# Causal masks behind the exponential on GpSimd, a third parts buffer, and denominators spread into the preceding attention

**Profile.** One profiled execution on the slowest core, in us unless ns is written; L12 is line 12 of the kernel. 1 busy time (PEld: TensorE's weight loads), 2 busy tenths in 40 slices (PEclk: granted clock), 3 DMA queues, 4 the chain that ended last, 5 costly groups with the idle time before them and its releaser, 6 DMA issues. The chain is left out here.

```text
span 4338.4 us, 56901 instructions
## 1 busy us (share of the span) xinstructions
PE 3648.8 (84%) x21744; PEld 1812.5 (42%) x21744; DVE 2135.0 (49%) x3744; ACT 2435.6 (56%) x3791; POOL 365.2 (8%) x218
## 2 busy tenths in 40 slices
PE   3877888888888878887888888888888778599999
PEld 2223333333343334333433333333333333388888
DVE  4431567356644575357536653556255756432121
ACT  1888853885377636874587448754785233222322
POOL 1000000010000000000000000000000000023332
PEclk8999999999899989999999999999999888789999
DMA  5435322732253325432541244324532122221111
GB/s 115 97 80 101 70 53 58 142 60 59 51 124 69 71 60 108 79 71 60 105 88 44 58 104 93 69 50 87 114 71 53 23 52 50 90 66 53 53 56 40
DMA packets 185181, 319.75 MB, mean 74 GB/s; under 512 B 28142, under 2 KB 62191, under 8 KB 183792
## 3 DMA queue, kind: packets, MB, share of 16 engines
q1 hardware_dynamic: 175952, 289.35, 30.8%
q0 software_dynamic: 8960, 26.75, 2.0%
HBM read 214.43 MB, written 102.37 MB: 73 GB/s over the span
## 5 line engine op out<-in xcount | busy, mean ns | idle before, releaser
L873 ACT ACTIVATE prob<-slot 128x1024 f32<-128x1024 f32 (+2 forms) x1280 | 1190.2, 939 | 1184.5 <-PE slot L773 657.4
L884 ACT ACTIVATE slot<-slot 128x1024 f32<-128x1024 f32 x1024 | 1045.9, 1022 | 80.3 <-PE slot L781 80.1
L769 PE MATMUL slot<-turned 99*128 99x512 bf16 (+6 forms) x3072 | 829.4, 344 | 236.9 <-DVE maxes L1125 60.9
L1125 DVE TENSOR_REDUCE maxes<-slot 128x1 f32<-128x768 f32 (+7 forms) x768 | 707.9, 954 | 339.8 <-PE slot L798 336.5
L781 PE MATMUL slot<-plain 96*128 96x512 bf16 x2048 | 620.4, 394 | 126.2 <-ACT slot L884 69.6
L813 PE MATMUL o_bank<-prob,vs 128*17 128x512 f32 (+3 forms) x6144 | 687.1, 522 | 10.2 <-DVE o_sb L1147 5.3
L769 PEld LDWEIGHTS slot<-turned 96*128 96x128 bf16 (+1 forms) x3072 | 281.2, 101 | 691.2 <-issue 168.3
L795 PE MATMUL slot<-turned 96*128 96x512 bf16 (+3 forms) x1536 | 411.7, 347 | 151.5 <-DVE maxes L1125 79.2
L773 PE MATMUL slot<-mask_sb,idb 128*128 128x128 bf16 x2048 | 403.7, 225 | 0.0
L915 POOL TENSOR_TENSOR tmp<-tmp,table_sb 128x1024 f32<-128x1024 f32 x64 | 159.2, 2488 | 2438.5 <-ACT tmp L856 1378.8
L781 PEld LDWEIGHTS slot<-plain 96*128 96x128 bf16 x2048 | 149.0, 99 | 449.4 <-ACT slot L884 187.6
(11 more groups left out here) (155 smaller groups left out, 3363.8 us busy)
## 6 DMA issues: line engine op xcount, KB each, us to landing
head_parts<-parts SPq DMA_DIRECT2D x288, 256.0 KB
turned<-head_parts SPq DMA_DIRECT2D x448, 128.0 KB, 8.3
plain<-head_parts SPq DMA_DIRECT2D x224, 128.0 KB, 7.0
turned<-head_parts SPq DMA_DIRECT2D x64, 384.0 KB, 6.1
turned<-head_parts SPq DMA_DIRECT2D x64, 256.0 KB, 6.6
plain<-head_parts SPq DMA_DIRECT2D x32, 384.0 KB, 4.5
xs<-in_x SPq DMA_DIRECT2D x9, 1024.0 KB, 17.8
plain<-head_parts SPq DMA_DIRECT2D x32, 256.0 KB, 5.3
```

The lines of the kernel that those rows point to most:

```text
L769: last = nc.tensor.matmul(dst, head(turned, g % 2, 1, j, rows_)[:, kb * P:(kb + 1) * P], head(turned, g % 2, 0, j, rows_)[:, lo:lo + w], s ...
L873: nc.scalar.activation(dst.rearrange("p (h n) -> p h n", h=heads)[:, :, 0:w], slot[:].rearrange("p (h n) -> p h n", h=heads)[:, :, 0:w], A ...
L884: nc.scalar.activation(slot[:], slot[:], ACT.Exp, scale=SCALE, accum_out=sums[:, qb, h:h + 1]).then_inc(drained(item), 1)
L1125: nc.vector.reduce_max(maxes[:].rearrange("p (j t) -> p j t", t=TT)[:, j:j + heads, qb], slot[:].rearrange("p (h n) -> p h n", h=heads)[:, ...
```

**Old kernel.**

- median of 3 runs: 4341.38 us (4331.35 to 4343.31)
- profiled execution, its own time: 4340.19 us
- its span: 4338.4 us
- mean granted TensorE clock: 0.937
- PE busy: 3648.8 us (84%)
- ACT busy: 2435.6 us (56%)
- DVE busy: 2135.0 us (49%)
- POOL busy: 365.2 us (8%)

**Task.**

```python
attn_num = jnp.exp(jnp.einsum('bhqd,bhkd->bhqk', q_rot, k_rot) / scale)
attn_den = jnp.exp(jnp.einsum('bhqd,bhkd->bhqk', q, k) / scale)
attn_den = jnp.sum(attn_den, axis=-1, keepdims=True)
attn = attn_num / attn_den
causal = jnp.tril(jnp.ones((c, c), jnp.float32))[None, None]
attn = jnp.where(causal == 0, 0.0, attn)
y = jnp.einsum('bhqk,bhkd->bhqd', attn, v)
...
x = x + mla_attention(rmsnorm(x, norm1_w), Wq, Wdkv, Wuk, Wuv, Wo, ln_g, ln_b)
x = x + moe(rmsnorm(x, norm2_w), gate_w, gate_b, W1, b1, W2, b2)
```

**Change tried.** In the numerators the mask is no longer added by a matmul ahead of the exponential: GpSimd writes zeros into `prob` after it. `prob` and `parts` have three buffers instead of two, and pv comes two steps behind its scores. The denominators are an even list over all 48 steps, and from the third sequence on over 66, of which the first 18 lie at the end of the preceding second attention; the plain stacks are loaded by items of their own. The addition of the output bias is cut into two halves and comes later in the list.

```diff
+PROBS = 3
+JOBS = 3
...
-             (13, ("residual", q)), (16, ("op", 0, 0, q)), (18, ("op", 0, 1, q)),
+             (13, ("residual", q)), (16, ("bias", 0, q)), (16, ("bias", 1, q)), (17, ("op", 0, 0, q)), (18, ("op", 0, 1, q)),
...
+AHEAD = 18
+SUMS = [(g, j, qb) for g in range(GROUPS) for qb in range(TT) for j in range(GROUP)]
...
+def sums_beside(s, q, a, ahead):
+    first = s - (NALL - AHEAD) if a else s + AHEAD * ahead
+    last = NALL + AHEAD * ahead
+    return [("den", 0, *x, q + 2 * a) for x in SUMS[first * len(SUMS) // last:(first + 1) * len(SUMS) // last]]
...
-        if a == 0:
-
-            per = 16 // (4 * half + 4)
-            at = per * (i - 4 * half)
-            dens = [("den", a, g, n % GROUP, 4 * half + n // GROUP, q) for n in range(at, at + per)]
-
-            early = per if i == NSTEP - 1 else per // 2
+        if a == 0 or s >= NALL - AHEAD:
+
+            dens = sums_beside(s, q, a, ahead)
+
+            early = len(dens) if i == NSTEP - 1 else len(dens) // 2
             own += dens[:early]
-        if s >= 1:
-            own.append(("pv", a, s - 1, q))
...
+        if s >= 2:
+            own.append(("pv", a, s - 2, q))
...
-    beside = [(0, ("group", 1, 1, q)), (NSTEP, ("group", 1, 2, q)), (2 * NSTEP, ("group", 1, 3, q))]
+    beside = [(0, ("group", 1, 1, q)), (NSTEP, ("group", 1, 2, q)), (2 * NSTEP, ("group", 1, 3, q)),
+              (NALL - AHEAD - 2, ("plain", 0, q + 2)), (NALL - 9, ("plain", 1, q + 2))]
...
-                                    head(turned, g % 2, 0, j, rows_)[:, lo:lo + w], start=True, stop=not diagonal)
-                                if diagonal:
-                                    last = nc.tensor.matmul(dst[:, 0:P], idb[:], mask_sb[:, 0, :],
-                                                            start=False, stop=True)
+                                    head(turned, g % 2, 0, j, rows_)[:, lo:lo + w], start=True, stop=True)
...
+                            if j == 0 and qb == 0:
+
+                                pe.wait_ge(plain_in[g % 2], 16 * plan.plained[(g, q)])
...
+                            if diagonal(s):
+                                pe.wait_ge(masked, plan.masked[("num", a, s, SCORE_SLOTS[i] - 1, q)] + 1)
...
-                        if kind == "residual":
-                            pool.wait_ge(residual_landed, 16 * (plan.residual[item] + 1))
+                        if kind == "bias":
+                            pool.wait_ge(residual_landed, 16 * (plan.residual[("residual", q)] + 1))
...
+                        elif item in plan.masked:
+
+                            a, s = item[1:3]
+                            for k in range(SCORE_SLOTS[s % NSTEP]):
+                                wait_drained(pool, ("num", a, s, k, q))
+                            n = plan.pv[("pv", a, s, q)]
+                            block_ = prob[:, n % PROBS, :].rearrange("p (h n) -> p h n", h=GROUP)[:, :, 0:P]
+                            nc.gpsimd.affine_select(block_, block_, [[0, GROUP], [1, P]], ALU.is_ge, 0.0, base=0,
+                                                    channel_multiplier=-1).then_inc(masked, 1)
...
-    nc = bacc.Bacc("TRN2", target_bir_lowering=False, num_devices=1)
+    nc = bacc.Bacc("TRN2", target_bir_lowering=False, num_devices=1, dynamic_dma_scratch_size=8192)
```

More of the change, by code:

```diff
@@ L133, in spread, with attention @@
     return items
-def attention(a, q, beside):
+AHEAD = 18
[4 more added lines that the diff above has]
+    return [("den", 0, *x, q + 2 * a) for x in SUMS[first * len(SUMS) // last:(first + 1) * len(SUMS) // last]]
+def attention(a, q, beside, ahead=True):
     items = []
@@ L154, in attention @@
         own = own[:len(own) - len(late)]
-        if a == 0:
-            per = 16 // (4 * half + 4)
-            at = per * (i - 4 * half)
-            dens = [("den", a, g, n % GROUP, 4 * half + n // GROUP, q) for n in range(at, at + per)]
-            early = per if i == NSTEP - 1 else per // 2
+        if a == 0 or s >= NALL - AHEAD:
+            dens = sums_beside(s, q, a, ahead)
+            early = len(dens) if i == NSTEP - 1 else len(dens) // 2
             own += dens[:early]
-        if s >= 1:
-            own.append(("pv", a, s - 1, q))
-        if s >= 2 and closes(s - 2):
-            own.append(("ot", a, (s - 2) // NSTEP, STEPS[(s - 2) % NSTEP][0], q))
+        if s >= 2:
+            own.append(("pv", a, s - 2, q))
+        if s >= 3 and closes(s - 3):
+            own.append(("ot", a, (s - 3) // NSTEP, STEPS[(s - 3) % NSTEP][0], q))
         own += late
-        if a == 0:
+        if a == 0 or s >= NALL - AHEAD:
             own += dens[early:]
@@ L209, in items_of_start, with groups_first, items_of_loop @@
     values = [(0, ("v", 0, 0, 1)), (0, ("v", 0, 1, 1))]
-    groups = [(0, ("group", 0, 1, 0)), (NSTEP, ("group", 0, 2, 0)), (2 * NSTEP, ("group", 0, 3, 0))]
+    groups = [(0, ("plain", 1, 0)), (0, ("group", 0, 1, 0)), (NSTEP, ("plain", 2, 0)), (NSTEP, ("group", 0, 2, 0)),
+              (2 * NSTEP, ("plain", 3, 0)), (2 * NSTEP, ("group", 0, 3, 0))]
     before, later = parted(project_first(0))
[L212 to L222, removed]
+    return (alone(before) + [("plain", 0, 0), ("group", 0, 0, 0)]
+            + attention(0, 0, merged(groups, later, [x for x in project_first(1) if x[1][0] not in ("v", "table")]), False)
+            + alone(values) + [("plain", 0, 1), ("group", 0, 0, 1)])
+def groups_first(ahead):
+    if ahead:
+        plains = [(2, ("plain", 2, 1)), (18, ("plain", 3, 1))]
+    else:
+        plains = [(0, ("plain", 1, 1)), (NSTEP, ("plain", 2, 1)), (2 * NSTEP, ("plain", 3, 1))]
+    return plains + [(0, ("group", 0, 1, 1)), (NSTEP, ("group", 0, 2, 1)), (2 * NSTEP, ("group", 0, 3, 1)),
+                     (3 * NSTEP, ("group", 1, 0, 0))]
+def items_of_loop(ahead=True):
+    return (attention(0, 1, merged(finish(-1), project_second(0), groups_first(ahead), maxima(0, 0, 3 * NSTEP + 3)), ahead)
             + second_attention(0, merged(project_first(2), [(3 * NSTEP, ("group", 0, 0, 2))])))
 def items_of_last():
-    groups = [(0, ("group", 0, 1, 1)), (NSTEP, ("group", 0, 2, 1)), (2 * NSTEP, ("group", 0, 3, 1)),
-              (3 * NSTEP, ("group", 1, 0, 0))]
     beside = merged(project_second(1), [(3 * NSTEP + 1, ("group", 1, 0, 1))], maxima(0, 1, 3 * NSTEP + 5))
-    return (attention(0, 1, merged(finish(-1), project_second(0), groups, maxima(0, 0, 3 * NSTEP + 3)))
+    return (attention(0, 1, merged(finish(-1), project_second(0), groups_first(True), maxima(0, 0, 3 * NSTEP + 3)))
             + second_attention(0, beside))
@@ L248, in items_of_all, with diagonal @@
     first = items_of_start()
-    items = first + [x for b in range(B - 2) for x in placed(items_of_loop(), b)]
+    items = first + [x for b in range(B - 2) for x in placed(items_of_loop(b > 0), b)]
     return items + placed(items_of_last(), B - 2) + placed(items_of_end(), B - 1), len(first)
+def diagonal(s):
+    half, kb, lo, w = STEPS[s % NSTEP]
+    return lo == kb * P
 class Plan:
@@ L264, in __init__ @@
         self.slot = number(lambda x: x[0] in self.USE_SLOT)
+        self.masked = number(lambda x: x[0] == "num" and diagonal(x[2]) and x[3] == SCORE_SLOTS[x[2] % NSTEP] - 1)
         self.bank = number(lambda x: x[0] in ("ot", "mx"))
@@ L284, in __init__ @@
             if x[0] == "group":
-                count[x[2] % 2] += 18 if x[1] == 0 else 9
+                count[x[2] % 2] += 9
                 self.stacked[x[1:]] = count[x[2] % 2]
@@ L290, in __init__ @@
         self.stack_total, self.max_total = count, mcount
+        self.plained, self.plain_total = {}, [0, 0]
+        for x in items:
+            if x[0] == "plain":
+                self.plain_total[x[1] % 2] += 9
+                self.plained[x[1:]] = self.plain_total[x[1] % 2]
     def job_of(self, a, u, rotated, q):
@@ L345, in build_sequences @@
         idb = sb("idb", [P, P], BF16)
-        mask_sb = sb("mask_sb", [P, 2, P], BF16)
+        mask_sb = sb("mask_sb", [P, P], BF16)
         table_sb = sb("table_sb", [P, 2, T])
@@ L375, in build_sequences @@
         maxes = sb("maxes", [P, GROUP * TT])
-        mrow = sb("mrow", [GROUP * TT, 2, P])
+        mrow = sb("mrow", [GROUP * TT, P])
         mpart = sb("mpart", [GROUP * TT, PARTS, P], BF16)
@@ L397, in build_sequences @@
         onehot_ready = sem("onehot_ready")
-        parts_out = [sem(f"parts_out{i}") for i in range(2)]
+        parts_out = [sem(f"parts_out{i}") for i in range(JOBS)]
         stack_in = [sem(f"stack_in{i}") for i in range(2)]
+        plain_in = [sem(f"plain_in{i}") for i in range(2)]
         pv_done = sem("pv_done")
+        masked = sem("masked")
         o_drained = sem("o_drained")
@@ L497, in _, with load_stack @@
                 def _(sp):
-                    def load_stack(dst, row, g, side, par):
+                    def load_stack(dst, row, g, side, landed):
                         h0 = GROUP * g
@@ L505, in load_stack @@
```

(86 more changed lines are left out.)

8 lines of the change are left out of this document (4 added, 4 removed).

**Effect.** Run time went down by 1.6%.

The changed kernel takes 4267.65 us (median of 4, 4266.1 to 4268.97) against 4336.36 us for the kernel before on the same chip: ratio 0.9841, interval 0.9822 to 0.986. It is 69 us faster; 151 us had been forecast.

The account below looks back on a forecast made before the run. The prediction took TensorE's instruction order to pace both attentions. From 4341 us it took 113 for masks and 70 for slot waits and added 35 for new waits: about 4193, stated as 4190 us, range 4080 to 4310.

Parts of the forecast that it names:

- 70 us for ScalarE's work being moved into its idle half: Both attentions: balanced ScalarE plus PV lagging two steps recovers some TensorE slot waits, 70 us over all sequences.
- 35 us for all the new waits: Charge for the last PV of each of 16 attentions and the earlier wait for the plain stacks: 35 us.
- The wait for the plain stacks: Earlier wait for the stacks, whose pieces land in 7.0 us: not hidden, charged within the 35 us.
- The price of one, 0.055 us: Numerators' mask matmul on TensorE: 128 columns cost about 0.055 us, from score matmul pairs starting 0.22 us apart.
- all 2048 of them (113 us): Numerators' mask matmuls removed from TensorE: together 113 us, nearly all on its path.
- 17.3 and 17.8 of 20 us: TensorE busy time alike in either attention, read as its instruction order pacing both; the first also waits for ScalarE slots.
- The selects on GpSimd: 512 numerator mask selects, estimated 1.2 us each, mostly hidden with PV two steps behind.
- The danger named for the slower side: In-order GpSimd delays masks on narrow diagonal steps: 0.7 us TensorE stall per select, 360 us, about 4520 us; chance 0.11 slower.

**Why the forecast had the direction and missed the size.**

The time fell by 69 us, from 4336.36 to 4267.65 us, where 151 us were forecast. 4267.65 us lies in the stated range of 4080 to 4310, but the gain is less than half of the forecast, and its largest source was not in the sum. That the time lies in the range is luck: with two parts buffers instead of three the changed kernel takes 4311.22 us, just outside it, so without the buffer that nobody had counted the change is worth 25 us.

**The main cause of the gain is the third parts buffer.** It was not a term of the sum at all. `parts` holds the bf16 parts of queries and keys until they are stored to DRAM. With that buffer alone the old kernel took 4283.48 us against 4336.16, 53 us less; with two buffers in the changed kernel it took 4311.22 us, 44 us more than the change. VectorE no longer stands still until earlier parts are stored (103.9 us in the trace of before, none after), so the maxima behind it in its list come sooner, and with them the slots that TensorE needs: TensorE's wait for the maxima fell from 79.2 us to 47.6 us in the old kernel with the third buffer, and is 66.4 us with three and 101.6 us with two in the changed one.

**The main loss is the early denominators.** The forecast credited 70 us for ScalarE's work being moved into its idle half, together with the later pv, and charged 35 us for all the new waits. Without any early denominators the changed kernel takes 4238.2 us, 29 us less. There were two errors.
- The balancing brought hardly anything. The forecast knew that the denominators take TensorE's matmuls along; the step that failed is that a balanced ScalarE would shorten TensorE's waits for slots. With 28 of them moved and no wait for stacks, the first attention was 18.0 us shorter and the second 18.1 us longer, and TensorE's idle time in the two together was 68.7 us against 68.9 us with none moved. The whole kernel was 10 us faster (4227.9 against 4238.2 us).
- The wait for the plain stacks was under-charged. The stack was asked for two steps ahead, and TensorE's first matmul on it began some 11 us after the request (1143.08 to 1154.59 us in one turn); TensorE stood 9.8 to 12.4 us in each of six turns, 67.3 us in all. With four steps more between request and first use, and six fewer denominators moved, the kernel went from 4267.65 to 4227.9 us, 40 us. The Trainium skill, in "DMA: Bandwidth & Descriptors", section "Rules for kernel authors", asks for issuing a transfer early and waiting on its semaphore late; this case agrees, with those 40 us.

**The masks were over-valued five times.** The price of one, 0.055 us, came from the spacing of matmuls in a dense stretch, and the step that failed was to count all 2048 of them (113 us) as lying on TensorE's path. Put back as matmuls they cost 22 us in the changed kernel and 21 us in the one without early denominators. In one first attention TensorE was busy 200.25 us with them and 193.61 us without, and the stage took 222.90 and 222.11 us: removal turned work into idle time. In the turns of the loop the removal shortened a second attention by 3.4 us on average and a first by 1.0. A TensorE that is busy for 17.3 and 17.8 of 20 us was read as the engine that sets the pace, while its order was also held by slots that ScalarE and VectorE had yet to empty: in the trace of the change, the denominators' matmuls alone waited 66.4 us for ScalarE, and the matmuls for the maxima 66.4 us for VectorE. The Trainium skill, in "Perfetto Trace Analysis", section "Identifying the Most-Contended Engine", says that the busy share of matmuls is not a good measure of how close that engine is to its limit, because pipelined matmuls look smaller in the trace. No run here measures that limit; what the runs show is that 88.6 us less of busy time (3611.7 to 3523.1 us) brought 22 us.

**The selects on GpSimd are hidden, as forecast.** With no mask at all on the numerators the time was 4269.19 us, the same. The danger named for the slower side, GpSimd delaying pv on narrow steps, did not come up: a select takes 0.73 us, and TensorE stood 5.8 us in all ahead of its pv matmuls.

**The lag of pv was lumped into the 70 us.** Alone in the old kernel, the second step of lag and the third `prob` buffer gain 35 us against the median of before measured with them (4304.83 against 4339.54). That part was real; of the part that hung on ScalarE's balance the runs show 10 us.

Added up as they were measured apart: 53 (parts buffer) + 35 (lag and buffer) + 21 (masks) - 29 (early denominators) = 80 us, against 69 measured. These effects need not add, since one can remove waits that another would also shorten. What exactly fills the remaining idle time of the first attention, the slots or the order of the list, was not isolated. The even spread of the denominators was not run alone either; the changed kernel without its selects and without early denominators, which keeps the lag, the third buffers and the spread, gained 81 us, and the lag and the parts buffer measured apart add up to 88 us, so no gain of the spread shows. The halved bias and the smaller DMA scratch of the change were not run alone.

**What to carry to other kernels.**

Where several engines walk one list in order, look for the wait with which a side engine holds up its own later items: a buffer waiting for its store on VectorE reached TensorE through the maxima, and taking that wait away was worth 44 to 53 us, while 2048 matmuls taken off TensorE were worth 21 or 22. A matmul taken out of a busy engine is worth its time only where that engine is not waiting on anything a moment later; compare busy and idle time per stage before counting it in full. When work is moved to an idle engine's quiet half, add what it brings along on the engine that feeds it, and give the transfer it needs as many steps of lead as its time to landing.

**What the runs showed of the hardware that had not been expected.**

TensorE works more slowly for some us after the wait for the plain stack has ended. Windows of 4 us around one such wait in after (stretch, busy us of PE, PEld, DVE, ACT and POOL, PEclk, DMA share, GB/s):

```profile
1140.00:1144.00 4.00, 3.55 (x24) 1.34 (x23) 2.69 (x3) 1.94 (x2) 0.00 (x0) 0.94 0.26 101
1144.00:1148.00 4.00, 0.84 (x7) 0.43 (x5) 2.54 (x4) 0.00 (x0) 0.00 (x0) 0.92 1.00 207
1148.00:1152.00 4.00, 0.00 (x0) 0.00 (x0) 0.00 (x0) 0.00 (x0) 0.00 (x0) 0.50 1.10 150
1152.00:1156.00 4.00, 1.41 (x4) 0.58 (x5) 0.00 (x0) 0.28 (x1) 0.00 (x0) 0.50 0.26 36
1156.00:1160.00 4.00, 4.00 (x13) 1.34 (x11) 2.05 (x2) 2.95 (x5) 0.00 (x0) 0.50 0.00 0
1160.00:1164.00 4.00, 3.74 (x22) 1.15 (x21) 2.63 (x3) 2.05 (x4) 0.00 (x0) 0.88 0.00 0
```

While TensorE stood, the granted clock fell from 0.92 to 0.50, that is to 1.2 GHz, and it was still 0.50 in the 4 us after work had resumed: two plain matmuls of 512 columns took 1.03 us at 1154.59 us, and 0.60 us at 1159.59 us in the run in which the denominators begin four steps later and the wait is gone. What this adds to the wait was not separated; of the 67.3 us of waiting 40 us came back in the whole time.

A smaller surprise is that 512 selects beside VectorE's work made no difference to the time (4269.19 us without, 4267.65 us with), although VectorE was busy 2167.8 us in the whole span with them and 2140.4 us without any mask on the numerators.
